# Attention B of a two-layer hybrid: column sums in PSUM, six tiles' half angle on TensorE, GpSimd squares one tile at a time

**Trace summary.** One profiled execution on the slowest core, in us unless ns is written; L12 is line 12 of the kernel. 1 busy time (PEld: TensorE's weight loads), 2 busy tenths in 40 slices (PEclk: granted clock), 3 DMA queues, 4 the chain that ended last, 5 costly groups with the idle time before them and its releaser, 6 DMA issues. The chain is left out here.

```text
span 3382.1 us, 28781 instructions; the slowest of 8 cores (3350.1 to 3382.1 us)
## 1 busy us (share of the span) xinstructions
PE 2287.0 (68%) x10724; PEld 857.8 (25%) x10788; DVE 2893.2 (86%) x2914; ACT 2334.6 (69%) x1888; POOL 881.8 (26%) x266
## 2 busy tenths in 40 slices
PE   4799999897636657565665656557565665656566
PEld 2233333443402212112222222212211222222223
DVE  3877775355679999999999999999999999999973
ACT  1266667200238779797887979788797887979792
POOL 0100000000132514325152342514325152442500
PEclk8799999777757778777777877778777877877777
DMA  2000000000100000000000000000000000000001
GB/s 67 17 16 16 16 16 6 29 0 14 59 26 10 0 10 1 10 10 1 10 0 10 10 0 10 0 10 1 10 9 1 10 1 10 8 2 10 0 0 36
DMA packets 28235, 39.70 MB, mean 12 GB/s; under 512 B 5824, under 2 KB 23104, under 8 KB 28096
## 3 DMA queue, kind: packets, MB, share of 16 engines
q1 hardware_dynamic: 28096, 37.86, 4.0%
HBM read 27.68 MB, written 9.96 MB: 11 GB/s over the span
## 5 line engine op out<-in xcount | busy, mean ns | idle before, releaser
L1255 PE MATMUL ab_psC<-ab_qs,ab_ks 97*128 97x512 bf16 (+1 forms) x2048 | 737.6, 462 | 603.2 <-DVE ab_f L1342 369.2
L1440 POOL TENSOR_TENSOR ab_f<-ab_f 128x4096 f32<-128x4096 f32 (+1 forms) x110 | 717.0, 6518 | 512.0 <-DVE ab_neg L1347 512.0
L1342 DVE TENSOR_SCALAR ab_f<-ab_psC 128x1024 f32<-128x1024 f32 x512 | 591.0, 1211 | 43.7 <-PE ab_sums L1299 31.8
L1359 DVE TENSOR_TENSOR ab_f<-ab_psC,ab_f 128x1024 f32<-128x1024 f32 x512 | 581.9, 1209 | 1.3 <-PE ab_psC L1260 0.8
L1455 ACT ACTIVATE ab_f<-ab_f 128x4096 f32<-128x4096 f32 x128 | 452.8, 3604 | 53.4 <-POOL ab_f L1434 30.7
L1475 ACT ACTIVATE ab_f<-ab_f 128x2048 f32<-128x2048 f32 x256 | 485.9, 1904 | 0.5
L1366 DVE SCALAR_TENSOR_TENSOR ab_f<-ab_neg,ab_f 128x4096 f32<-128x4096 uint8 (+1 forms) x112 | 456.3, 4105 | 0.0
L1491 ACT ACTIVATE ab_f<-ab_f 128x4096 f32<-128x4096 f32 x128 | 451.1, 3603 | 3.7 <-DVE ab_f L1359 3.5
L1255 PEld LDWEIGHTS ab_psC<-ab_qs,ab_ks 97*128 97x128 bf16 (+1 forms) x2048 | 159.8, 107 | 1105.4 <-DVE ab_f L1342 479.1
L446 DVE TENSOR_REDUCE aa_pmax<-aa_ps 128x1 f32<-128x512 f32 (+3 forms) x640 | 357.0, 605 | 92.3 <-PE aa_ps L566 56.7
L549 ACT ACTIVATE aa_pt<-aa_ps 128x512 f32<-128x512 f32 (+3 forms) x640 | 305.8, 549 | 146.8 <-PE aa_ps L566 142.5
(11 more groups left out here) (183 smaller groups left out, 2065.5 us busy)
## 6 DMA issues: line engine op xcount, KB each, us to landing
f_ew<-in_expert_w SPq DMA_DIRECT2D x4, 1024.0 KB
aa_q<-parts_a_q SPq DMA_DIRECT2D x32, 96.0 KB
aa_k<-parts_a_k SPq DMA_DIRECT2D x32, 96.0 KB
parts_b_q<-pb_part SPq DMA_DIRECT2D x24, 128.0 KB
parts_b_k<-pb_part SPq DMA_DIRECT2D x24, 128.0 KB
ab_qs<-parts_b_q SPq DMA_DIRECT2D x16, 192.0 KB
ab_ks<-parts_b_k SPq DMA_DIRECT2D x16, 192.0 KB
X<-in_x SPq DMA_DIRECT2D x4, 512.0 KB, 8.2
```

Of the source, the lines that this page charges most:

```text
L1255: last = nc.tensor.matmul(out[:, c:c + BANK], ks[0:rows, i * P:(i + 1) * P], qs[0:rows, q0 + c:q0 + c + BANK], start=True, stop=kind == "c ...
L1342: nc.vector.tensor_scalar(place_of(n), psC[n % PSC][:], CLIP, -CLIP, ALU.min, ALU.max).then_inc(c_taken, 1)
L1359: nc.vector.tensor_tensor(place_of(n), psC[n % PSC][:], place_of(n), ALU.mult).then_inc(c_taken, 1)
L1440: nc.gpsimd.tensor_tensor(cosines, cosines, cosines, ALU.mult).then_inc(squared, 1)
```

**Old kernel.**

| | before |
|---|---|
| median of the runs | 3362.11 us |
| span of the profiled execution, core 0, the slowest | 3382.1 us |
| spans of the 8 cores in it | 3350.1 to 3382.1 us |
| busy: VectorE (DVE) | 2893.2 us, 86% |
| busy: ScalarE (ACT) | 2334.6 us, 69% |
| busy: TensorE (PE) | 2287.0 us, 68% |
| busy: GpSimd (POOL) | 881.8 us, 26% |
| root of a pair of tiles (L1455) / arctangent (L1491) | 3604 / 3603 ns each |
| signs of a pair (L1347), median / longest | 2284 / 4755 ns |
| table load on ScalarE | 1.28 us |
| VectorE by fortieths of the span | `3877775355679999999999999999999999999973` |
| ScalarE by fortieths of the span | `1266667200238779797887979788797887979792` |

**Computes.**

```python
q = l2norm(to_heads(q)); k = l2norm(to_heads(k)); v = to_heads(v)
cos = einsum('bhsd,bhtd->bhst', q, k)
g_dist = arccos(clip(cos, -1 + EPS, 1 - EPS))
attn_score = (1 + g_dist) ** (-3.2)
n_r = sum(attn_score, axis=-1); n_c = sum(attn_score, axis=-2)
k_tilde = n_r ** (-1) [..., :, None] * attn_score * n_c ** (-1) [..., None, :]
probs = k_tilde / maximum(sum(k_tilde, axis=-1, keepdims=True), 1e-12)
out = einsum('bhst,bhtd->bhsd', probs, v)
```

**Patch.** The column sums `ncol` and their reciprocals `rcol` lie in PSUM; the values are scaled from `rcol`. Tiles 5, 7, 9, 11, 13 and 15 get their half angle on TensorE, as two matmuls for a bank (scaled to right angles) in place of four. GpSimd squares every tile of heads 1 to 15 by itself, and waits for the signs of pair i before tile i (for all signs from tile 7 on); ScalarE squares all pairs of head 0. The signs of pair p-1 stand ahead of the clips of pair p, and all half angles of VectorE ahead of the first scaling. `qs` and `ks` are two buffers each, the second in a part of `X`. The orders of TensorE and ScalarE in the last part of a head follow.

```diff
-AHEAD = 4
-BY_PE = (10, 11, 14)
-FIRST_BY_SCALAR = (2, 5)
-SQUARE_AT = 5
+BY_PE = (5, 7, 9, 11, 13, 15)
...
+run_after = {p: [r for r, tiles in enumerate(runs) if tiles[0] // 2 == p] for p in range(PAIRS)}
...
-    qs = sb("ab_qs", [P, T], BF16, ctx=ctx)
-    ks = sb("ab_ks", [P, T], BF16, ctx=ctx)
+    spare = [X[:, NT // 2 + CH * i:NT // 2 + CH * (i + 1), :].rearrange("p t c -> p (t c)").bitcast(BF16) for i in range(2)]
+    qs = [sb("ab_qs", [P, T], BF16, ctx=ctx)[:], spare[0]]
+    ks = [sb("ab_ks", [P, T], BF16, ctx=ctx)[:], spare[1]]
     neg = sb("ab_neg", [P, NT, T], mybir.dt.uint8, ctx=ctx)
     two = sb("ab_two", [P, P], mybir.dt.uint8, ctx=ctx)
-    minus_right = sb("ab_minus_right", [P, len(RIGHT_ANGLE), P], BF16, ctx=ctx)
-    ncol = sb("ab_ncol", [P, NT], ctx=ctx)
+    minus_one = sb("ab_minus_one", [P, P], BF16, ctx=ctx)
+    per_right = sb("ab_per_right", [P, P], ctx=ctx)
...
-    sums = ps("ab_sums", [P, 2, P], ctx=ctx)
+    sums = ps("ab_sums", [P, 4, P], ctx=ctx)
     acc, psT = sums[:, 0, :], sums[:, 1, :]
+    ncol, rcol = sums[:, 2, 0:NT], sums[:, 3, 0:NT]
...
             load(0)
-            for h in range(1, H):
-                sp.wait_ge(c_ready, number(h, "cosines", 0))
+            load(1)
+            for h in range(2, H):
+                sp.wait_ge(c_ready, number(h - 1, "cosines", 0))
                 load(h)
...
-                nc.tensor.matmul(psX[:], identf[:], f[:, i, c:c + BANK], start=True, stop=False)
-                for m in range(len(RIGHT_ANGLE)):
-                    last = nc.tensor.matmul(psX[:], minus_right[:, m, :], neg8[:, i, c:c + BANK], start=False,
-                                            stop=(m == len(RIGHT_ANGLE) - 1))
-                last.then_inc(part_ready, 1)
+                nc.tensor.matmul(psX[:], per_right[:], f[:, i, c:c + BANK], start=True, stop=False)
+                nc.tensor.matmul(psX[:], minus_one[:], neg8[:, i, c:c + BANK], start=False,
+                                 stop=True).then_inc(part_ready, 1)
...
+                    minus_half_angle(h, 3 * p + 1)
                     if more:
                         cosines(h + 1, p, range(PSC))
-                    minus_half_angle(h, 2 * p + 1)
+                    minus_half_angle(h, 3 * p + 2)
                     products(h, p)
+                    minus_half_angle(h, 3 * p + 3)
                     if more:
                         cosines(h + 1, p, range(PSC, per_pair))
-                    minus_half_angle(h, 2 * p + 2)
...
+                link = Linked(dve, scale_steps, (head * PAIRS + p) * scale_links)
                 dve.wait_ge(f_ready, head * NT + 2 * p + 2)
-                nc.vector.reciprocal(vst[:, tiles, HD], ncol[:, tiles]).then_inc(scale_steps, 1)
-                dve.wait_ge(scale_steps, head * PAIRS + p + 1)
+                link(nc.vector.reciprocal(rcol[:, tiles], ncol[:, tiles]))
+                link(nc.vector.tensor_copy(vst[:, tiles, HD], rcol[:, tiles]))
                 nc.vector.tensor_tensor(vst[:, tiles, 0:HD], VO[:, head, tiles, :],
-                                        vst[:, tiles, HD:HD + 1].broadcast_to([P, 2, HD]), ALU.mult).then_inc(scaled, 1)
+                                        rcol[:, tiles].unsqueeze(2).broadcast_to([P, 2, HD]), ALU.mult).then_inc(scaled, 1)
...
-                for run in range(AHEAD):
+                for run in range(n_runs):
                     half_angles(h, run)
                 for p in range(PAIRS):
                     scale_values(h, p)
-                    if p + AHEAD < n_runs:
-                        half_angles(h, p + AHEAD)
-                    elif more and p > 0:
-                        pair_signs(h + 1, p - 1)
-                    if more and p == 0:
-                        for i in range(2):
-                            clip_cosines(h + 1, 0, range(i * per_tile, (i + 1) * per_tile))
-                            signs(h + 1, i, i)
-                    elif more:
+                    if more:
+                        if p > 0:
+                            pair_signs(h + 1, p - 1)
                         clip_cosines(h + 1, p)
-                        if p + 1 + AHEAD < n_runs:
-                            pair_signs(h + 1, p)
...
         @block.gpsimd
         def _(pool):
-            for h in range(H):
-                for i in range(2):
-                    pool.wait_ge(neg_ready, h * NT + i + 1)
-                    last = nc.gpsimd.tensor_tensor(f[:, i, :], f[:, i, :], f[:, i, :], ALU.mult)
-                last.then_inc(squared, 1)
-                for p in squares_of(h)[1:]:
-                    cosines = flat(2 * p, min(2 * p + 1, NT - 2))
-                    pool.wait_ge(neg_ready, h * NT + 2 * p + 2)
-                    nc.gpsimd.tensor_tensor(cosines, cosines, cosines, ALU.mult).then_inc(squared, 1)
+            for h in range(1, H):
+                for i in range(NT):
+                    pool.wait_ge(neg_ready, h * NT + min(2 * i + 2, NT))
+                    nc.gpsimd.tensor_tensor(f[:, i, :], f[:, i, :], f[:, i, :], ALU.mult).then_inc(squared, 1)
         @block.scalar
         def _(act):
             def root_pair(head, p):
                 pair = flat(2 * p, 2 * p + 1)
-                if p in squares_of(head):
-                    act.wait_ge(squared, sum(len(squares_of(h)) for h in range(head)) + squares_of(head).index(p) + 1)
+                if head > 0:
+                    act.wait_ge(squared, (head - 1) * NT + 2 * p + 2)
...
-                nc.scalar.activation(f[:, i, c:c + BANK], psX[:], ACT.Ln, bias=1.0, scale=-2.0).then_inc(part_logged, 1)
+                nc.scalar.activation(f[:, i, c:c + BANK], psX[:], ACT.Ln, bias=1.0,
+                                     scale=-float(np.pi)).then_inc(part_logged, 1)
...
-                    if p == (SQUARE_AT if h > 0 else PAIRS - 1):
-                        act.wait_ge(neg_ready, (h + 1) * NT)
-                        nc.scalar.activation(f[:, NT - 1, :], f[:, NT - 1, :], ACT.Square).then_inc(last_squared, 1)
-                    if p == PAIRS - 1:
-                        act.wait_ge(last_squared, h + 1)
                     root_pair(h, p)
                 for p in range(PAIRS):
                     act.wait_ge(c_taken, number(h, "numerators", (p + 1) * per_pair))
                     nc.scalar.activation(flat(2 * p, 2 * p + 1), flat(2 * p, 2 * p + 1), ACT.Arctan).then_inc(arctaned, 1)
                 nc.scalar.preload_act_table_set("natural_log_exp_and_others")
-                log_run(h, 0)
+                for run in run_after[0]:
+                    log_run(h, run)
+                log_part(h, 0)
                 for p in range(PAIRS):
-                    if p == 1:
-                        log_run(h, 1)
-                    if p > 0:
-                        if p + 1 < n_runs:
-                            log_run(h, p + 1)
-                        if 2 * p - 1 < n_bank_parts - 1:
-                            log_part(h, 2 * p - 1)
                     power(h, 2 * p)
-                    if 2 * p - 1 == n_bank_parts - 1:
-                        log_part(h, 2 * p - 1)
+                    log_part(h, 3 * p + 1)
+                    if p == PAIRS - 1:
+                        log_part(h, 3 * p + 2)
                     power(h, 2 * p + 1)
-                    if 2 * p < n_bank_parts:
-                        log_part(h, 2 * p)
+                    if p < PAIRS - 1:
+                        log_part(h, 3 * p + 2)
+                        for run in run_after[p + 1]:
+                            log_run(h, run)
+                        log_part(h, 3 * p + 3)
```

More of the change, by code:

```diff
@@ L1193, in attention_b_stage @@
                 neg8 = neg[:].bitcast(mybir.dt.float8e4)
-                cleared, stacks_in = sem("cleared"), sem("stacks_in")
+                cleared, stacks_in = sem("cleared"), [sem("stacks_in0"), sem("stacks_in1")]
                 c_ready, c_taken = sem("c_ready"), sem("c_taken")
                 neg_ready = sem("neg_ready")
-                squared, first_squared, last_squared = sem("squared"), sem("first_squared"), sem("last_squared")
+                squared, first_squared = sem("squared"), sem("first_squared")
                 rooted, arctaned = sem("rooted"), sem("arctaned")
@@ L1203, in attention_b_stage @@
                 acc_copied, u_turned, out_steps = sem("acc_copied"), sem("u_turned"), sem("out_steps")
-                n_loads, out_links = 16 * (len(q_runs) + len(k_runs)), 4
+                n_loads, out_links, scale_links = 16 * (len(q_runs) + len(k_runs)), 4, 2
                 def number(head, kind, n):
                     return (2 * head + (kind == "numerators")) * n_units + n
-                def squares_of(head):
-                    return [p for p in range(PAIRS) if head > 0 or p not in FIRST_BY_SCALAR]
                 def place_of(n):
@@ L1227, in load @@
                                 src = parts_b["q"][head:head + 1, part].broadcast_to([terms, HD, T])
```

(37 more changed lines are left out.)

**Estimate beforehand.** VectorE bounds attention B before; afterwards a new chain through GpSimd's squares sets a 144 us head. Fifteen heads +20 us, last head +23, head 0 -11: +32, shaded to +18, giving 3380 us, range 3320 to 3430.

**After the run.** The edit cost 2.5% of the run time.

The changed kernel takes 3458.92 us, the median of 5 runs (3441.32 to 3504.08), against 3360.94 us (median of 5) for the kernel before, run beside it: ratio 1.0248, 95% interval [1.0182, 1.0314]. It is slower, and lies above the predicted range of 3320 to 3430 us.

The account below looks back on a forecast made before the run.

Parts of the forecast that it names:

- ScalarE's waits for `psX`: Attention B, single `psX`: TensorE fits a third part into each pair; 0.7 us of wait a pair, 5 us a head.
- the pitch of a head before: Attention B before the change: 142.6 us between two heads, from 1177.1 to 3315.9 us over 15.
- the shading: Whole kernel: the sum of +32 us lowered to +18 because the waits are the soft term.
- VectorE is freed by some 22 us a head: Attention B: small product with PSUM sums frees some 16 us a head, three fewer half angles 6; VectorE about 120 us.
- The new chain through the squares sets a head: Attention B: powers, signs, nine squares, root, arctans, logarithms and powers take 137.6 us, about 139 with hand-overs, 144 with waits.
- The ends: First and last heads of attention B: last head +23 us by the chain, head 0 -11 us without GpSimd squares.
- the second buffers are off the path: Attention B: the stacks' second buffer is off the chain; no time was put on it.
- The strongest way to the other side: Attention B: third part costs ScalarE no wait, a head takes 139 us, kernel near 3320 us; faster by over 0.5%: 0.27.

**Why the prediction failed in size and held in its main mechanism.**

The main cause is the hold of GpSimd's squares behind the signs. Tiles 7 to 15 may be squared only after the last signs of a head; the nine squares take 32.1 us in a row, ScalarE must finish all eight roots before the first arctangent, and the last root therefore comes 35.8 us after the last signs (12.5 before). With each tile squared right behind the signs of its own pair, and nothing else changed, the kernel took 3266.2 us instead of 3458.9, with a steady head of 138.2 us instead of 148.5. Some 150 of those 193 us lie in attention B.

The prediction had this chain, and added up +32 us for the kernel, shaded to +18. The steps that failed are ScalarE's waits for `psX` (put at 5 us a head, 10.7 measured), the pitch of a head before, the shading, and what it put at nothing: the setup of attention B, and cores that reach it late. Measured are +98 us; the profiled execution's slowest core, core 5, took 105 us more than the same core before, some 58 of them in attention B from its first clip to its last power, 5 in its setup, 39 ahead of it and 2 behind it.

- **VectorE is freed by some 22 us a head: right in size.** 2893.2 us busy became 2510.1, 24 us a head, and a steady head has 118.0 us of it where it had 142.5 (120 predicted). The small product of the scaling went from 2.20 to 0.19 us. But the reason given, the sums in PSUM, was not what freed it. With the sums back in SBUF and the hold kept the product takes 0.19 us as well, for no square runs then; and in the kernel before, the reciprocals in PSUM alone left a head at 145.1 us, as half angles and signs took over 236 of the product's 258 us. The Trainium skill has the rule behind it ("SBUF — State Buffer", section "Who interferes with whom"): VectorE and GpSimd share a pair of ports as an exclusive lock, and a VectorE instruction with at most one SBUF input outside the two-port modes keeps clear of it. The traces agree for what has two inputs in SBUF and for what reads PSUM: before, the small product takes up to 7.03 us, the length of a square of 7.01, while clips and multiplications out of PSUM stay at 1.2 us in every run. The signs, with one input in SBUF, take up to 4.75 us beside a square and 2.29 alone; they pass 1.8 elements a nanosecond in each partition where the clips pass 0.85, so the exception of the two-port modes may be theirs, but no run here tests that.
- **The new chain through the squares sets a head: right, link by link.** Last power to last signs 9.8 us (10.1 predicted), nine squares 32.1 (32.4), arctangents 28.2 (28.2).
- **Wrong: ScalarE's waits for `psX`, put at 5 us a head.** They are 10.7. The estimate was one wait of 0.7 us a pair. In the steady pairs it is 0.9; the first three pairs wait 0.5 to 1.5 us more than once, and the last tile's two parts, one behind the other through one buffer, 2.8 us. The reason given, cosines on TensorE that wait for clips, is not needed for it: the last head has no cosines to make, and ScalarE waited 9.3 us for `psX` there (8.1 to 12.8 by core). With three tiles on TensorE in place of six, the hold kept and the sums in SBUF, the waits fell to 4.7 us, but a head took only 2.5 us less, as VectorE had three more half angles to make. ScalarE's own work in that stretch was about 1 us above the estimate too. A head came to 148.5 us, not 144.
- **Wrong: the head before, put at 142.6 us.** It is 145.4. That number was 15 intervals between the last steps of the output of each head, and the last interval is short: head 15's step follows its own end, not the start of another head. The two errors partly cancel: +3.1 us a head measured, +1.4 predicted, or +43 against +20 over the heads between.
- **The ends: near in size, the last head by luck.** Head 0 took 13 us less (11 predicted). From its last signs to its last power the last head took 137.0 us in place of 104.5, +32 where +23 was predicted, because that sum had no wait for `psX`; but the stretch ahead of the last signs was 14 us shorter, which the sum left out too. From power to power it is +18.
- **Wrong: the second buffers are off the path.** Through a head they are, but clearing them puts two more memsets ahead of the first clip, which comes 5 us later.
- **Wrong: the shading from +32 to +18 us.** No row stood behind it. The same core compared took 48 to 58 us more in attention B, and 5 us in its setup.
- **Not foreseen: late cores.** Ahead of attention B the code is unchanged, but in the profiled execution cores 4 and 5 reach the first clip at 976 to 979 us, the other six at 936 to 942; the granted clock over the first 300 us was 0.85 on those two and 0.90 to 0.91 on the others. 3458.9 us holds some 40 us of such a delay. The change has no edit there, and what sets it off stays open; but all five executions of the changed kernel had cores that far apart (22 us or more), against 11 of the 26 executions of the kernel before that were timed beside the experiments, so that the change makes it more frequent is not ruled out. Without it the cores, at 3407 to 3423 us, lie inside the range, though still 50 us and more above the kernel before.
- **The strongest way to the other side, no wait for `psX` and 139 us a head, did not come.** The same 138 us did come by removing the hold, with the waits for `psX` even longer (16.6 us): what counts is which chain ends last.

**What to carry to other kernels.**

A wait for a shared resource is charged to whatever stands in front of it. Before a cure is costed by the row that shows the wait, ask which job stands there next: here 258 us taken off one VectorE job came back as 236 us on two others. And when work is held back to avoid a collision, count how much of it is left behind the last release: nine squares of 3.6 us behind the last signs cost more than twice what the collisions did (18.5 against 8.2 us a head). Check a pitch between repeated units on an interval of like ends; the last unit is not like the others.

**What the runs showed of the hardware that was not expected.**

TensorE's granted clock moved with the change (1 stands for 2.4 GHz, 0.5 for 1.2 GHz): over the long middle of attention B (1500 to 3300 us) it was 0.77 before and 0.80 to 0.83 after. Within a head of the changed kernel it was 0.91 to 0.92 through logarithms and powers, where the cosines and parts run, and 0.52 to 0.64 in the first 10 us of the next roots. The last head, which has no cosines to make, was granted 0.78 through its logarithms and powers.

The collisions between VectorE and GpSimd show in VectorE's times alone. GpSimd's square of 128x2048 took 3.60 us in every profiled run, with VectorE's colliding half angles and signs up to 6.5 us longer than alone (8.82 against 2.28 us).
